# Edge tables with four consecutive rows per partition, and a sum of three rows on PE in round 3

## The diff under test

A group's rows in an edge table are laid out so that a partition's four rows are consecutive in DRAM, as node rows were already; the slots by which rows are gathered are worked out to match. In round 3 PE adds the three own rows in PSUM by three products with the identity (one of them five times the identity), and DVE adds that sum to the scaled neighbour rows. The waits of the loads and of ACT go by the new sum.

```diff
         def edge_rows(t, g):
-            return t[bass.ds(g * C, C), :].rearrange("(j p) d -> p j d", p=P)
+            return t[bass.ds(g * C, C), :].rearrange("(p j) d -> p j d", j=J)
...
                         if r == 3:
                             if not isinstance(k, int) or k:
-                                wait(sp, "e_var", 2 * PAIRS + g - 2, sep=True)
+                                wait(sp, "own_ps", g - 2, sep=True)
...
+                def own_rows(b):
+
+                    g = 2 * k + b
+                    if r != 3:
+                        return
+                    if isinstance(k, int) and k == 0 and b == 0:
+                        for i in (1, 2):
+                            wait(pe, f"m{i}_sb", AFTER[2].stop - 1)
+                        pe.wait_ge(s["diag"], 11)
+                    wait(pe, "own_used", g - 2)
+                    wait_dma(pe, got_self[b], 3 * (k + 1), LOAD)
+                    for i, by in enumerate((ident5, ident, ident)):
+                        one = mm(ps[own_bank[b]][0:P, 0:J * D], by[0:P, 0:P], flat(self_in[i][b]), start=i == 0,
+                                 stop=i == 2)
+                    one.then_inc(s["own_ps"], 1)
...
                     edge_in(A)
                     edge_in(B)
+                    own_rows(A)
                     edge_out(A)
+                    own_rows(B)
                     edge_out(B)
...
                         if not isinstance(k, int):
-                            wait(act, "e_var", 2 * PAIRS + g - 2, sep=True)
+                            wait(act, "own_used", g - 2)
                         by_col(e1[b], rows(r_bank(r, b)), "rcnt", g).then_inc(s["e_ps_free"], 1)
...
                     if r == 3:
-                        q = Steps(dve, s["step3"], 2 * J + 3, g)
-                        wait_dma(dve, got_self[b], 3 * (k + 1), LOAD)
-                        q.inc(v.tensor_tensor(e3[b][:, :, :], self_in[1][b][:, :, :], self_in[2][b][:, :, :], ALU.add))
+                        q = Steps(dve, s["step3"], 2 * J, g)
+                        wait(dve, "own_ps", g)
                         wait(dve, "e_ps_free", 2 * PAIRS + g)
-                        q.wait()
-                        q.then(v.tensor_tensor(e1[b][:, :, :], e1[b][:, :, :], e3[b][:, :, :], ALU.add))
-
                         wait(dve, "e_rdy", G - 2)
-                        q.then(v.scalar_tensor_tensor(out=flat(e2[b]), in0=flat(self_in[0][b]), scalar=5.0,
-                                                      in1=flat(e1[b]), op0=ALU.mult, op1=ALU.add))
+                        v.tensor_tensor(e2[b][:, :, :], rows(own_bank[b]), e1[b][:, :, :], ALU.add
+                                        ).then_inc(s["own_used"], 1)
+                        wait(dve, "own_used", g)
                         q.then(stats(q, e2[b], e_st[b], e_mv[b]))
```

More of the change, by code:

```diff
@@ L170, in gnn_kernel @@
                   for i in range(3)]
+        ident5 = length_all[:, 2368:2368 + D]
         emb = sb("emb", [BLOCKS * NB, WIDE])
@@ L246, in gnn_kernel @@
             "u_step z_step z_step2 u_step2 u_var u_std u_scl x_out_rdy loc1_ps loc1_sb loc2_ps loc2_sb v_rdy "
-            "e_T e_dT_sb scan own_sum e_rows e_mean e_ps_free e_var e_std e_rdy e_shift e_w e_vv "
+            "e_T e_dT_sb scan own_sum own_ps own_used e_rows e_mean e_ps_free e_var e_std e_rdy e_shift e_w e_vv "
             "step0 step3 step7 step8 root_T root_cut root_put root_in lane_set diag "
@@ L359, in gnn_kernel @@
         find_bank = ("h1", "h2")
+        own_bank = ("h1", "h2")
         local_bank = ("x2T", "xT")
@@ L983, in radial @@
                     pe.wait_ge(s["p_found"], 2 * PAIRS)
+                if r == 3:
+                    wait(pe, "own_used", 2 * PAIRS - 1)
                 if r in (1, 2):
@@ L1498, in slot_columns @@
                 q = Steps(dve, s["slots"], 2, 0)
-                st.inc(v.tensor_scalar(col["tile1"][:, :], col["tile1"][:, :], float(P), float(-P - 1),
+                st.inc(v.tensor_scalar(col["d7"][:, :], col["j1"][:, :], 0.5, None, ALU.is_ge))
+                st.then(v.tensor_scalar(col["e7"][:, :], col["tile1"][:, :], float(J - 1), None, ALU.add))
+                st.inc(v.tensor_scalar(col["tile1"][:, :], col["tile1"][:, :], float(P), float(-P - J),
                                        ALU.mult, ALU.add))
-                st.inc(v.tensor_scalar(col["d7"][:, :], col["j1"][:, :], 0.5, None, ALU.is_ge))
-                st.wait()
-                st.then(v.tensor_tensor(col["j1"][:, :], col["j1"][:, :], col["tile1"][:, :], ALU.add))
+                st.then(v.tensor_copy(slot_or_zero[:, :], col["e7"][:, :]))
+                st.then(v.tensor_scalar(slot_or_zero[:, :], slot_or_zero[:, :], J - 1, None, ALU.bitwise_and))
+                st.then(v.tensor_copy(col["e7"][:, :], slot_or_zero[:, :]))
+                st.then(v.scalar_tensor_tensor(out=col["tile1"][:, :], in0=col["e7"][:, :], scalar=float(1 - P),
+                                               in1=col["tile1"][:, :], op0=ALU.mult, op1=ALU.add))
+                st.then(v.scalar_tensor_tensor(out=col["j1"][:, :], in0=col["j1"][:, :], scalar=float(J),
+                                               in1=col["tile1"][:, :], op0=ALU.mult, op1=ALU.add))
                 st.inc(v.tensor_scalar(col["c7"][:, :], col["j1"][:, :], float(-E), None, ALU.add))
@@ L1810, in bias_rows @@
                                         ).then_inc(s["diag"], 1)
+                v.tensor_scalar(ident5[:, :], ident[:, :], 5.0, None, ALU.mult).then_inc(s["diag"], 1)
             def finish(r):
```

## What the kernel has to compute

```python
x = _layernorm(x + _L0_gnn_ref(x, W, b, src, dst, 100000))   # mean over neighbours, then @ W
x = _layernorm(x + _L1_gnn_ref(edge_index, x))               # three propagations, mean of four terms
x = _layernorm(x + _L2_gnn_ref(x, W1, b1, W2, b2, W3, b3, edge_index))
x = _layernorm(x + _L3_gnn_ref(x, edge_attr_3, edge_weight, src, dst, 100000, ...))
# each of them gathers rows by source and sums them by destination:
msgs = x[src] * norm[:, None]
out = jax.ops.segment_sum(msgs, dst, num_segments=n)
```

## Baseline

| | before |
|---|---|
| time, median of 3 runs | 3952.71 us (3938.16 to 3962.14) |
| time of the profiled execution | 3932.16 us |
| its span | 3930.4 us |
| PE busy | 2753.6 us (70%) |
| DVE busy | 3046.3 us (78%) |
| ACT busy | 2089.7 us (53%) |
| POOL busy | 2444.1 us (62%) |
| DMA, mean over the span | 154 GB/s |
| DMA packets | 708372, of which 579161 under 2 KB |
| chain that ended last | DVE 32%; issue 19%; PE 12%; POOL 12%; ACT 10%; DMA 7%; SPq 5% |

### Its profile

The page is one execution under the profiler, slowest core; times in us unless marked ns, Lnnn a source line. Parts: engine busy times, 40 slices in busy tenths (PEclk is TensorE's granted clock), DMA queues, the critical chain, the costliest instruction groups (busy, mean ns, idle before and its releaser), DMA issues.

```text
span 3930.4 us, 78142 instructions
## 1 busy us (share of the span) xinstructions
PE 2753.6 (70%) x15852; PEld 2140.7 (54%) x15852; DVE 3046.3 (78%) x10031; ACT 2089.7 (53%) x5343; POOL 2444.1 (62%) x2367
## 2 busy tenths in 40 slices
PE   3777778888888863336888888888888323366665
PEld 3666665666566642224666666657666222244453
DVE  5888785777688967875998688868888788676666
ACT  1111115777689961214888788868888545311111
POOL 4777773444356645654777567756775665477776
PEclk9777778999999985557999999989999555577777
DMA  3554547898886769995666556655665565433332
GB/s 94 143 142 136 144 123 143 238 246 245 205 165 154 153 145 174 184 181 149 169 175 169 147 167 170 167 146 155 173 169 146 153 159 151 111 99 98 96 98 75
DMA packets 708372, 604.85 MB, mean 154 GB/s; under 512 B 90945, under 2 KB 579161, under 8 KB 708206
## 3 DMA queue, kind: packets, MB, share of 16 engines
q1 hardware_dynamic: 637886, 461.46, 40.7%
q0 software_dynamic: 70400, 142.50, 20.1%
HBM read 348.97 MB, written 256.46 MB: 154 GB/s over the span
## 4 chain that ended last, share of the span: by engine, by line
DVE 32%; issue 19%; PE 12%; POOL 12%; ACT 10%; DMA 7%; SPq 5%; DVEq 2%; ACTq 1%; POOLq 0%
POOL g_src L651 6%; DVE v_sb L1684 5%; SPq L308 4%; DVE v_sb L1687 4%; DVE u_st L1550 4%; POOL g_dst L651 3%; DVE run L1649 3%; DMA loc<-table 3%; POOL out_dram L725 3%; DVE z_st L1550 2%; ACT e_out L1082 2%; PE ps_h L758 2%; ACT x_out L1082 2%; DVE u_mv L1553 2%; DMA table<-loc 2%
## 5 line engine op out<-in xcount | busy, mean ns | idle before, releaser
L651 POOL DMA_INDIRECT g_src<-table,index_slot_or_zero x600 | 611.8, 1020 | 583.0 <-PE ps_e L747 223.0
L651 POOL DMA_INDIRECT g_src<-table,index_slot_or_local x712 | 717.7, 1008 | 397.7 <-issue 212.8
L1082 ACT ACTIVATE x_out<-v_sb,u_nb,u_rs 125x128 f32<-125x128 f32 x1000 | 411.6, 496 | 0.0
L1649 DVE TENSOR_TENSOR_SCAN run<-mask,run,ps_e 128x500 f32<-128x500 f32 (+1 forms) x175 | 219.2, 1252 | 237.3 <-PE ps_e L747 210.4
L651 POOL DMA_INDIRECT e<-table,index_slot_or_local x288 | 302.3, 1050 | 76.9 <-issue 72.8
L752 PE MATMUL ps_r<-ident,run 128*125 128x128 f32 x400 | 94.7, 375 | 356.4 <-DVE run L1649 354.3
L896 PE MATMUL ps_h<-x2T,w_gcn 128*128 128x500 f32 x500 | 262.2, 606 | 88.4 <-ACT x2T L1082 86.8
L758 PEld LDWEIGHTS ps_h<-w_gcn,h2T 128*125 128x125 f32 x2000 | 261.5, 193 | 69.2 <-issue 64.4
L752 PEld LDWEIGHTS ps_r<-ident,run 128*125 128x125 f32 x400 | 71.5, 252 | 412.8 <-DVE run L1649 411.8
L651 POOL DMA_INDIRECT g_src<-in_x_dram,index_src x200 | 209.0, 1045 | 103.5 <-issue 58.8
L758 PEld LDWEIGHTS ps_z<-w_sage_self,xT 128*125 128x125 f32 x2000 | 247.0, 188 | 48.2 <-issue 43.5
(11 more groups left out here) (300 smaller groups left out, 7750.8 us busy)
## 6 DMA issues: line engine op xcount, KB each, us to landing
table<-e_out SPq DMA_DIRECT2D x400, 224.0 KB
g_dst<-table SPq DMA_DIRECT2D x228, 224.0 KB
x_in<-in_x_dram SPq DMA_DIRECT2D x200, 224.0 KB
out_dram<-x_out SPq DMA_DIRECT2D x200, 224.0 KB
table<-loc SPq DMA_DIRECT2D x150, 224.0 KB
loc<-table SPq DMA_DIRECT2D x150, 224.0 KB
e<-table SPq DMA_DIRECT2D x72, 224.0 KB
work<-in_dst_ext_dram SPq DMA_DIRECT2D x50, 250.5 KB
```

Source lines behind the costliest of these rows:

```text
L651: pool.indirect_dma_start(out=dst[:, j, :], out_offset=None, in_=src, in_offset=bass.IndirectOffsetOnAxis(ap=index[:, j:j + 1], axis=0)).t ...
L1082: return nc.scalar.activation(out_, in_, func, bias=bias, scale=scale)
L1649: v.tensor_tensor_scan(run[b][:, :], mask[:, bass.ds(g * C, C)], ps[e_bank(r, b)][:, 0:C], run[1 - b][:, C - 1:C], ALU.mult, ALU.add).then ...
```

## Timing with the edit

About level: a run takes 0.4% less time than it did.

The kernel after takes 3933.64 us (median of 20 runs, 3920.69 to 3953.44) against 3952.01 us before (20 runs, 3932.53 to 3965.89): a ratio of 0.996, 95% interval 0.9947 to 0.9974. It is faster by 0.4%, about 18 us, where 96 us were forecast. The two profiled executions are 3932.16 and 3931.68 us, so this pair of traces can't place those 18 us; they do show where the forecast 96 us are not.

A forecast was written before the change was run, and what follows sets the result against it. Round 3 was taken as bound by DMA transfers, with POOL next. Savings of 70 us there, 18 in round 1 and 10 elsewhere, less some 2 for slots, gave 96 us: 3857 us, 3805 to 3912 in 8 of 10 cases.

The forecast's parts named there:

- the forecast 96 us: Whole kernel: saving summed from round 3, round 1 and the other rounds, less the further slot operations; 3857 us predicted.
- The forecast gain: Round 3: an iteration falls from 14.1 to 11.3 us, 25 x 2.8 = 70 us saved.
- the forecast 11.3: Round 3: us taken per iteration, after 9.6 for transfers, 10.6 for POOL, and PE at 12.2 or half.
- the rate: Round 3: longer pieces let DMA move 271 GB/s at full use, against 196; 2.6 MB need 9.6 us.
- That transfers bind round 3: Round 3: DMA engines 95% busy at 186 GB/s, against 82% for DVE and 30% for PE.
- That DVE falls from 11.6 to 8.9 us an iteration: Round 3: of DVE's three sums of 0.69 us one stays, from about 11.6 to about 8.9 us.
- its clock between the two levels: PE in round 3: 12.2 us an iteration at 1.2 GHz, half at 2.4 GHz; a clock between expected.
- a rival: Round 3: PE at 1.2 GHz or its in-order products add 7.3 us; 60 us more, about 4000 us; slower 0.07.
- Round 1, 18 us by shorter pieces: Round 1: 0.5 MB of edge stores go from 196 to 271 GB/s, 0.7 us an iteration, 18 us in 25.
- The other rounds, 10 us: Rounds 0, 4 to 6, 7 and 8: shorter transfers give 10 us in all.
- The larger slot computation: Further slot operations of the new layout: some 2 us of cost.

## Review

### Why the prediction was wrong

**The main cause.** The forecast gain sat in round 3: 70 of 96 us, an iteration from 14.1 to 11.3 us. The round stayed at 14.1 us, since what filled the DMA engines was untouched by the change: by an estimate from the number of edges and nodes, about 78% of the entries that the gathers of rounds 1 to 3 read are one and the same zero row, and in round 3 such a gather of 64 KB held each DMA engine for 0.75 us before and 0.82 us after, against 0.23 us for gathers of the same size in round 4, where rows differ. With 500 zero rows in place of the one, and nothing else changed, that time fell to 0.29 us and the kernel before became 1.28% faster (ratio 0.9872, 0.983 to 0.9915; 3890.7 us against 3942.1 beside it). With them the kernel after took 3883.9 us, so a second limit stood close to the first: with the sums on PE, round 3 hung on a loop through own-row loads with one set of buffers and PE's products. In the kernel after itself the chain of round 3 is this loop, with loads that took 5.9 us to land; but a second set of buffers alone, which cuts it, left an iteration at 13.9 us, with gathers that took up to 8.7 us to land in the loop's place. With 500 zero rows and a second set of buffers, loaded an iteration earlier, the kernel took 3849.5 us with the change and 3895.8 us without it. So the change is worth about 46 us, 1.2%, once neither limit is in its way, and 0.4% as it stands. An iteration of round 3 then takes 11.6 us, near the forecast 11.3, but 13.0 without the change and not 14.1, since the kernel before gains by the zero rows too: even so the forecast 96 us are not reached.

**The step that failed** is the rate: the prediction took the 244 GB/s at 90% of round 1 as what pieces of 2 KB make of the engines, 271 GB/s at full use, and gave round 3 its 2.6 MB in 9.6 us. Round 1 differs from round 3 in more than its pieces: there the gathers held 28.7% of the engines' time, in round 3 42.4%, and its other transfers, mostly stores, took 0.611 x 3200 / 42.66 = 46 us of engine time per MB. The length of the pieces is worth 12% of the engine time per byte (58 to 51 us per MB of SP's transfers), or 17% in the kernels with 500 zero rows (0.644 x 3200 / 31.34 = 66 to 0.557 x 3200 / 32.65 = 55 us per MB), not the 28% of 196 to 271 GB/s. And it acts on SP's transfers alone; the share of the gathers, 42% of the engine time before, rose by 5.0 points while that of SP's transfers fell by 5.7. Why it rose isn't shown. The engine time of each queue in rounds 1 and 3, beside its bytes, shows in the trace of before already that the two rounds differ in this way.

**That transfers bind round 3** is right, the engines were full. But "95% busy" was read as bytes that need the engines, when nearly half of it was engines held by slow reads.

**That DVE falls from 11.6 to 8.9 us an iteration** is right in size (82 to 61 us of 100, which is 11.6 to 8.6), but the round got no shorter by it: only with 500 zero rows, and without the change, was the chain of round 3 DVE's work alone (13.0 us an iteration).

**PE**: the forecast had its clock between the two levels, 1.2 and 2.4 GHz, and there it was (granted 0.50 before, 0.81 after, of 2.4 GHz); its products took 0.72 to 0.83 us on average. What was not priced in the sum is their place: PE stands them ahead of the transposes back, and they waited 30.7 us for loads in 240 us. The prediction named as a rival that this puts them into the chain of an iteration and costs 60 us. Half of it is borne out: they are 25% of the chain of round 3 in the kernel after (1600 to 1632 us), and PE's sums without the new layout gave a ratio of 1.0026 (0.9998 to 1.0054), so they brought nothing, but cost about 6 us and not 60.

**Round 1, 18 us by shorter pieces**: not seen. From its first scan to that of round 2 the profiled executions show 443.1 us before and 448.0 us after, and the rate from 800 to 1000 us went from 244 to 239 GB/s. Kernels with the same layout and zero rows have the same round 1, so the other profiles tell how far single executions scatter: with one zero row 443.1, 443.8 and 451.4 us in the old layout and 448.0, 443.9 and 437.8 in the new, with 500 zero rows 423.4 and 432.5 in the old and 434.3 and 434.8 in the new. So the 500 zero rows shorten round 1 as well (means of 446 to 428 us and of 443 to 435), and a gain of 18 us by longer pieces doesn't show.

**The other rounds, 10 us**: about right. Rounds 4 to 7, from first scan to first scan, took 1577.1 us before and 1564.1 us after, 13 us less; the five profiled kernels with the old layout show 1567.3 to 1587.9 us there (mean 1578), the five with the new 1561.9 to 1567.9 (mean 1565). The layout alone made the kernel 0.55% faster (0.9922 to 0.9969); in its profiled execution round 3 is 344.3 - 335.1 = 9 us shorter and rounds 4 to 7 (1561.9 us) are 15 us shorter. The larger slot computation cost 12.3 - 10.5 = 1.8 us between the last two scans of round 0, as forecast (2 us).

**Left open.** In the profile after, round 1 begins 9 us later than before. Of the ten profiled kernels, four began it at 635.2 to 638.5 us, all with the old layout and with PE's granted clock at 0.71 to 0.72 in the 50 us before 640 us; six began it at 641.6 to 647.3 us with the clock at 0.57 to 0.60, the five with the new layout and one with the old. So the delay goes with the clock of that stretch; whether the layout brings it about wasn't settled. The 18 us of the medians are placed in part only: about 13 of them lie in rounds 4 to 7.

### What to carry to other kernels

A DMA share of 95% says that engines are held, but not by what: set each queue's engine time against its bytes before pricing a change of layout, and compare one kind of transfer between rounds that differ in one thing. Don't point missing entries of a gather at one common row; spread them over many (here 500, one for each place in a group), which here gave more than the change did. And when work is moved from a busy engine to an idle one, look at where in that engine's order it stands and how many sets of buffers feed it; a gain may need the second limit removed as well.

### What the runs showed of the hardware

In round 3, gathers most of whose entries read one DRAM row (an estimated 78%) held the DMA engines about three times as long as gathers of which these entries read 500 rows: 0.75 to 0.82 us against 0.27 to 0.29 us an engine for 64 KB, with all else kept. Why a single row is slower to read was not tried.

While these gathers were slow, other transfers on the same engines were slow to land as well: in the kernel with the change, an own-row load in the chain of round 3 took 5.9 us with one zero row and 4.0 us with 500 (medians of 10 each, 5.1 to 6.9 and 2.9 to 4.7).

PE's granted clock in round 3 went from 0.50 to 0.81 when its busy share went from 30% to 67%, and with six products more per iteration four transposes back took 0.60 us instead of 1.22.
